# A gated linear recurrence in runs of 16 tokens: two chains of 8 joined by one product, with six of the levels in a TensorE loop

### What is the reference?

```python
# B = 8 sequences, T = 512 tokens, D = 128 = H * M (8 heads of 16)
h = _layernorm(x) * (1 + ca) + sa                # sa, ca, ga, sb, cb, gb from c @ wmod, one row per sequence
hn = _rmsnorm(h, norm_w)
v = (hn @ W_v.T).reshape(B, T, H, M)
gates = softmax((hn @ W_a.T).reshape(B, T, H, M, M + 1), axis=-1)
a0, A = gates[..., 0], gates[..., 1:]            # A: a 16 x 16 matrix per head and token
def step(state, inp):                            # the recurrence, 512 steps
    At, ut = inp                                 # ut = a0 * v
    new = einsum('bhij,bhj->bhi', At, state) + ut
    return (new, new)
x = x + ga * (h + h_out @ W_out.T)               # h_out: the states of all steps
h2 = _layernorm(x) * (1 + cb) + sb
logits = h2 @ router_weight.T + router_bias      # top 4 of 8, softmax over them -> combine
gate, up = split(einsum('nd,ejd->nej', h2, gate_up_proj) + bias, 2)
gate = minimum(gate, 7); up = clip(up, -7, 7)
act = (up + 1) * gate * sigmoid(1.702 * gate)
x = x + gb * sum_e combine[:, e] * (act_e @ down_proj_e.T + down_bias_e)
```

### What does the change do?

Runs become 16 tokens, 32 in all. A run is two chains of 8: for each chunk of 128 tokens the chains x = 0 (first halves of the 8 runs) and x = 1 (second halves) go through levels 1 to 7, 36 matmuls a unit (four of them put the inputs into PSUM with the identity, in place of GpSimd's addition, and the other 32 accumulate onto them), and then one joining product of 36 matmuls makes the whole run's matrix. The last result of the right chain is padded by ScalarE and turned by VectorE for this. The matrices of a level and its inputs are written to one tile and copied by a DMA inside SBUF (`fetch`) into one of three fixed slots, so that levels 2 to 7 of a chunk can be a loop of two passes over three levels; level 1 has a slot of its own. The loop reads factors from fixed tiles, and GpSimd copies each of them to its place among the gates (`archive`). Tokens within a chunk are laid out level by level. The state ahead of each chain is spread over a diagonal by GpSimd and multiplied on TensorE by a matrix that marks equal heads (`choose`), in place of GpSimd's three picking operations; the right chain's start is the filled-in end of the left chain.

Beside this, GpSimd takes over the clamp of `up` and multiplies the output weights, the down weights and the first residual by the gates ahead of their use, so VectorE's gated sums and final additions go away (TensorE adds the residuals with the identity, ScalarE copies them out). The router's bias enters as a product with a row of ones. Banks and the order of every engine's list are new; TensorE does levels 2 to 7 of a chunk without other work between them.

```diff
-RUN = 8
-PART = 64
-NPART = T // PART
-RUNS = PART // RUN
-LEVELS = RUN - 1
+
+RUN = 16
+HALF = 64
+RUNS = P // RUN
+DEPTH = RUN // 2
+LEVELS = DEPTH - 1
 PAD = 2 * M
 WIDE = 2 * M1
 QUADS = P // PAD
+MATS = RUNS * PAD
+STEP = MATS + RUNS
+FACT = RUNS * M1
 
 TURNS = ((1, 4), (4, 8))
 NT = len(TURNS)
 NPAD = 2
 NB = 3
 
-
-UNITS = [
-    (0, 1), (0, 2), (0, 3), (1, 1), (0, 4), (1, 2), (0, 5), (1, 3), (0, 6), (1, 4), (2, 1), (0, 7),
-    (2, 2), (1, 5), (2, 3), (3, 1), (1, 6), (2, 4), (3, 2), (1, 7), (2, 5), (3, 3), (4, 1), (2, 6),
-    (3, 4), (4, 2), (2, 7), (3, 5), (4, 3), (3, 6), (5, 1), (4, 4), (5, 2), (3, 7), (4, 5), (5, 3),
-    (6, 1), (4, 6), (5, 4), (6, 2), (4, 7), (5, 5), (6, 3), (7, 1), (5, 6), (6, 4), (7, 2), (5, 7),
-    (6, 5), (7, 3), (6, 6), (7, 4), (6, 7), (7, 5), (7, 6), (7, 7),
+SLOTS = 3
+FIRST_SLOT = SLOTS
...
+        mats = sb("mats", [P, 2, LEVELS, 2, STEP])
+        slot = sb("slot", [P, SLOTS + 1, 2, STEP])
+        factor = sb("factor", [P, SLOTS, 2, FACT])
+        pad_last = sb("pad_last", [P, RUNS, PAD])
+        mat_last = sb("mat_last", [P, RUNS, PAD])
+        whole = sb("whole", [P, NCH * RUNS, 2, M1])
+        states = sb("states", [P, NCH * RUNS + 1, 2, M1])
+        ends = sb("ends", [P, NCH * RUNS + 1])
...
-        def step_bank(k):
-            return ps[:, k % 2 * BANK:k % 2 * BANK + RUNS * M1].rearrange("p (c k) -> p c k", k=M1)
-
-        def dn_bank(k):
-            return ps[:, (2 + k % 2) * BANK:(2 + k % 2) * BANK + D]
+        def step_bank(x):
+            return ps[:, (5 + x) * BANK:(5 + x) * BANK + FACT].rearrange("p (r k) -> p r k", k=M1)
...
+            def fetch(c, l):
+                part = 0 if l < TURNS[1][0] else 1
+                sp.wait_ge(turned_ok, NT * (2 * c + 1) + part + 1)
+                sp.wait_ge(u_ok, 2 * (2 * c + 2))
+                at = FIRST_SLOT if l == 1 else (l - 2) % SLOTS
+                if l > 1 + SLOTS:
+                    before = units_done(c, l - SLOTS)
+                elif c:
+                    before = units_done(c - 1, 1 if l == 1 else l + SLOTS)
+                else:
+                    before = 0
+                if before:
+                    sp.wait_ge(step_ps[0], before)
+                    sp.wait_ge(step_ps[1], before)
+                sp.dma_start(slot[:, at, :, :], mats[:, c % 2, l - 1, :, :]).then_inc(slot_full[at], 16)
+
+
...
+            def fold_dn(k):
+                pool.wait_ge(sign_step, SIGNS)
+                pool.wait_ge(in_dn, 32)
+                part = dn[:, 2 * k:2 * k + 2, :, :].rearrange("p e q d -> p (e q) d")
+                nc.gpsimd.tensor_tensor(part, part, gb_alpha[:, :].unsqueeze(1).broadcast_to([P, 2 * KI, D]), ALU.mult
+                                        ).then_inc(dn_ok, 1)
+
...
-            def add_inputs(h, l):
-                pool.wait_ge(step_ok, UNIT_AT[h, l] + 1)
-                pool.wait_ge(u_ok, 2 * (h + 1))
-                g, u = gates_of(h), runs_of(u_sb, h)
-                nc.gpsimd.tensor_tensor(g[:, :, l, 0], g[:, :, l, 0], u[:, :, l], ALU.add).then_inc(step_u_ok, 1)
-
...
+                c, x = divmod(h, 2)
+                pool.wait_ge(norm_ok[x], c + 1)
+                pool.wait_ge(v_ok, c + 1)
+                if c >= 2:
+                    pool.wait_ge(step_ps[0], units_done(c - 2, LEVELS))
+                    pool.wait_ge(step_ps[1], units_done(c - 2, LEVELS))
+                g, v = gates_of(h), levels_of(v_sb, h)
+                nc.gpsimd.tensor_tensor(g[:, 0, :, 0], g[:, 0, :, 0], v[:, 0, :], ALU.mult).then_inc(u_ok, 1)
+                nc.gpsimd.tensor_tensor(mats[:, c % 2, :, x, MATS:STEP], g[:, 1:DEPTH, :, 0], v[:, 1:DEPTH, :], ALU.mult
+                                        ).then_inc(u_ok, 1)
+
+
+            def archive(c, l):
+                pool.wait_ge(step_ps[0], units_done(c, l + 1))
+                pool.wait_ge(step_ps[1], units_done(c, l + 1))
+                to = gates[:, c * P:(c + 1) * P, :].rearrange("p (x l r) k -> p x l (r k)", x=2, r=RUNS)[:, :, l, :]
+                nc.gpsimd.tensor_copy(to, factor[:, (l - 1) % SLOTS, :, :]).then_inc(kept[(l - 1) % SLOTS], 16)
+
...
+            def diag(c, x):
+                if c:
+                    pool.wait_ge(chosen_ps[x], c)
+                else:
+                    pool.wait_ge(mask_set, 1)
+                if x == 0:
+                    pool.wait_ge(scan, 2 * (RUNS * c + RUNS - 2) + 1)
+                    state = ends[:, RUNS * c:RUNS * (c + 1)]
+                else:
+                    pool.wait_ge(y_ok[0], c + 1)
+                    state = yt[:, c * P:(c + 1) * P].rearrange("p (r l) -> p l r", l=RUN)[:, DEPTH - 1, :]
+                nc.gpsimd.tensor_tensor(spread[:, x, :, 1:M1], state.unsqueeze(2).broadcast_to([P, RUNS, M]),
+                                        mask[:, 1:M1].unsqueeze(1).broadcast_to([P, RUNS, M]), ALU.mult
+                                        ).then_inc(spread_ok[x], 1)
+
...
+            def clamp_up(m, e):
+                k = m * E + e
+                pool.wait_ge(up_ok, k + 1)
+                nc.gpsimd.tensor_scalar(up[:, k % NB, :], up[:, k % NB, :], 1.0 + LIMIT, 1.0 - LIMIT, ALU.min, ALU.max
+                                        ).then_inc(clamp_ok, 1)
...
+            def step_out(c, x, l):
+                act.wait_ge(step_ps[x], units_done(c, l))
+                kept_before = 2 * c + (l - 1) // SLOTS
+                if kept_before:
+                    act.wait_ge(kept[(l - 1) % SLOTS], 16 * kept_before)
+                nc.scalar.activation(factor[:, (l - 1) % SLOTS, x, :].rearrange("p (r k) -> p r k", k=M1), step_bank(x), ACT.Copy
+                                     ).then_inc(factor_ok[x], 1)
+
+            def last_left(c):
+                act.wait_ge(step_ps[0], units_done(c, LEVELS))
+                nc.scalar.activation(gates_of(2 * c)[:, DEPTH - 1, :, :], step_bank(0), ACT.Copy).then_inc(left_ok, 1)
+
+            def last_right(c):
+                act.wait_ge(step_ps[1], units_done(c, LEVELS))
+                if c:
+                    act.wait_ge(turn_last_ok, c)
+                nc.scalar.activation(pad_last[:, :, 0:M], step_bank(1)[:, :, 1:M1], ACT.Copy, scale=even)
+                nc.scalar.activation(pad_last[:, :, M:PAD], step_bank(1)[:, :, 1:M1], ACT.Copy, scale=odd).then_inc(right_ok, 1)
+                nc.scalar.activation(gates_of(2 * c + 1)[:, DEPTH - 1, :, :], step_bank(1), ACT.Copy).then_inc(right_ok, 1)
+
+            def whole_out(c):
+                act.wait_ge(pair_ps, c + 1)
+                at = slice(c * RUNS, (c + 1) * RUNS)
+                nc.scalar.activation(whole[:, at, 0, :], step_bank(0), ACT.Copy, scale=even)
+                nc.scalar.activation(whole[:, at, 1, :], step_bank(0), ACT.Copy, scale=odd).then_inc(whole_ok, 1)
+
+            def choose_out(c, x):
+                act.wait_ge(chosen_ps[x], c + 1)
+                if c:
+                    act.wait_ge(terms_ok[x], c)
+                nc.scalar.activation(chosen[:, x, :, :].rearrange("p r k -> p (r k)"), bank_of(("chosen", c, x))[:, 0:FACT], ACT.Copy
+                                     ).then_inc(chosen_ok[x], 1)
+
...
+            def turn_last(c):
+                dve.wait_ge(right_ok, 2 * c + 1)
+                if c:
+                    dve.wait_ge(pair_ps, c)
+                nc.vector.transpose(mat_last[:, :, :].rearrange("p r m -> p (r m)"), pad_last[:, :, :].rearrange("p r m -> p (r m)")
+                                    ).then_inc(turn_last_ok, 1)
 
...
-            def fill_terms(h):
-                dve.wait_ge(chosen_ok, h + 1)
-                if h:
-                    dve.wait_ge(y_ok, h)
-                nc.vector.tensor_tensor(terms[:, :, :, :], gates_of(h)[:, :, 0:LEVELS, :],
-                                        chosen[:, h % 2, :, :].unsqueeze(2).broadcast_to([P, RUNS, LEVELS, M1]), ALU.mult
-                                        ).then_inc(terms_ok, 1)
...
+            def fill_terms(c, x):
+                n = DEPTH if x == 0 else DEPTH - 1
+                dve.wait_ge(chosen_ps[x], c + 1)
+                if c:
+                    dve.wait_ge(y_ok[x], c)
+                if x == 0:
+                    dve.wait_ge(left_ok, c + 1)
+                    for s in range(SLOTS):
+                        dve.wait_ge(kept[s], 16 * (2 * c + 2))
+                state = bank_of(("chosen", c, x))[:, 0:FACT].rearrange("p (r k) -> p r k", k=M1)
+                nc.vector.tensor_tensor(terms[:, x, 0:n, :, :], gates_of(2 * c + x)[:, 0:n, :, :],
+                                      state.unsqueeze(1).broadcast_to([P, n, RUNS, M1]), ALU.mult).then_inc(terms_ok[x], 1)
+
+            def fill_states(c, x):
+                n = DEPTH if x == 0 else DEPTH - 1
+                dve.wait_ge(terms_ok[x], c + 1)
+                to = yt[:, c * P:(c + 1) * P].rearrange("p (r l) -> p l r", l=RUN)[:, x * DEPTH:x * DEPTH + n, :]
```

(210 more changed lines are left out.)

1192 lines of the change are left out of this document (565 added, 627 removed).

### What does the profiler show before the change?

The page is one execution under the profiler, slowest core; times in us unless marked ns, Lnnn a source line. Parts: engine busy times, 40 slices in busy tenths (PEclk is TensorE's granted clock), DMA queues, the critical chain, the costliest instruction groups (busy, mean ns, idle before and its releaser), DMA issues. The chain is left out here.

```text
span 207.1 us, 9554 instructions; the slowest of 8 cores (203.9 to 207.1 us)
## 1 busy us (share of the span) xinstructions
PE 140.3 (68%) x4164; PEld 128.6 (62%) x4164; DVE 143.9 (70%) x457; ACT 98.2 (47%) x284; POOL 49.2 (24%) x115
## 2 busy tenths in 40 slices
PE   0297399759455345455346458799988599788993
PEld 0096299649345345355345456799977589676983
DVE  1347399999466727387706736756899889999665
ACT  2222868966255233356116112184555175636970
POOL 2320000442102002451001415350252126121300
PEclk9999969966655555555555555555999969999999
DMA  3998000000000000000000000000000000000000
GB/s 91 274 305 303 21 0 8 3 3 3 8 3 8 3 3 6 3 3 6 3 3 6 3 3 6 5 3 5 3 0 5 13 0 0 13 4 0 2 16 13
DMA packets 2937, 6.01 MB, mean 29 GB/s; under 512 B 968, under 2 KB 2128, under 8 KB 2640
## 3 DMA queue, kind: packets, MB, share of 16 engines
q1 hardware_dynamic: 2464, 5.34, 8.3%
q10 hardware_dynamic: 432, 0.07, 0.2%
HBM read 5.14 MB, written 0.26 MB: 26 GB/s over the span
## 5 line engine op out<-in xcount | busy, mean ns | idle before, releaser
L1235 PE MATMUL ps<-gates,turned 32*32 32x17 f32 x3584 | 52.5, 205 | 42.6 <-issue 39.6
L1235 PEld LDWEIGHTS ps<-gates,turned 32*32 32x32 f32 x3584 | 48.8, 143 | 46.9 <-issue 42.3
L1281 PE MATMUL ps<-h2t,gu_sb 128*128 128x128 f32 x256 | 38.4, 307 | 0.6 <-ACT sg L482 0.4
L447 ACT ACTIVATE gates<-ps 128x136 f32<-128x136 f32 x48 | 13.7, 286 | 50.0 <-PE ps L1235 50.0
L1281 PEld LDWEIGHTS ps<-h2t,gu_sb 128*128 128x128 f32 x256 | 35.2, 218 | 1.7 <-ACT sg L482 1.3
L311 POOL TENSOR_TENSOR gates<-gates,u_sb 128x8 f32<-128x8 f32 x48 | 14.0, 293 | 73.9 <-ACT gates L447 73.7
L691 DVE STREAM_TRANSPOSE turned<-pad 128x768 f32<-128x768 f32 (+1 forms) x16 | 17.5, 1103 | 17.5 <-ACT pad L440 17.5
L478 ACT ACTIVATE up<-ps,bgu 128x128 f32<-128x128 f32 x64 | 20.5, 381 | 17.1 <-DVE hid L803 9.8
L1293 PE MATMUL ps<-dn_sb,hid 128*128 128x128 f32 x128 | 20.1, 291 | 3.5 <-DVE hid L803 1.8
L482 ACT ACTIVATE sg<-ps,bgu 128x128 f32<-128x128 f32 x64 | 20.8, 394 | 0.0
L1293 PEld LDWEIGHTS ps<-dn_sb,hid 128*128 128x128 f32 x128 | 16.7, 196 | 5.7 <-DVE hid L803 3.2
(11 more groups left out here) (100 smaller groups left out, 186.5 us busy)
## 6 DMA issues: line engine op xcount, KB each, us to landing
gu_sb<-gu SPq DMA_DIRECT2D x1, 2048.0 KB, 13.1
wl_sb<-wl SPq DMA_DIRECT2D x3, 384.0 KB, 6.8
dn_sb<-dn SPq DMA_DIRECT2D x1, 1024.0 KB
sg<-wmod SPq DMA_DIRECT2D x1, 256.0 KB, 8.1
out<-res SPq DMA_DIRECT2D x4, 64.0 KB, 1.6
x_sb<-x SPq DMA_DIRECT2D x1, 192.0 KB, 4.2
sg<-wmod SPq DMA_DIRECT2D x1, 128.0 KB, 3.6
cst_sb<-cst ACTq DMA_DIRECT2D x1, 65.0 KB, 4.0
```

What stands on the lines that cost most here:

```text
L447: nc.scalar.activation(gates_of(h)[:, :, l, :], step_bank(k), ACT.Copy).then_inc(step_ok, 1)
L1235: last = nc.tensor.matmul(step_bank(k)[rows, c, :], turned[rows, h, c, l - 1, :], left_of[rows, c, l - 1, :], start=True, stop=True)
L1281: last = nc.tensor.matmul(bank[:, q * P:(q + 1) * P], gu[:, e, q * P:(q + 1) * P], h2t[:, m % 2, :], start=True, stop=True)
```

### How fast was the old version?

| | before |
|---|---|
| median time, 3 runs | 209.91 us (209.62 to 210.27) |
| span of the profiled execution, slowest core | 207.1 us (cores 203.9 to 207.1) |
| TensorE matmul busy, count | 140.3 us, x4164 |
| VectorE busy, count | 143.9 us, x457 |
| ScalarE busy, count | 98.2 us, x284 |
| GpSimd busy, count | 49.2 us, x115 |
| DMA queue "q8 instruction" over the span | 33 packets, 0.54 MB |

### Faster or slower?

The edit cost 5.2% of the run time.

The changed kernel takes 220.9 us (median of 5 runs, 220.31 to 221.64) against 209.91 us (5 runs, 209.62 to 210.27). The ratio is 1.0515, 95% interval 1.0492 to 1.0537: slower by 5.2%, where 187 us had been forecast. In some executions the cores of one die run slower at a lower granted clock; each ratio here compares executions without this, so it can differ a little from the quotient of the two medians.

A forecast was written before the change was run, and what follows sets the result against it. TensorE's unit list, held back by instruction supply, was taken to set the pace mid-kernel. Expert start near 105 us, 64 us of experts and 14 us of chunk 3 end near 184; plus 2.8 us gives 187 us, range 176 to 204.

The forecast's parts named there:

- the recurrence takes 76 us in place of 108: TensorE's levels over four chunks: some 19 us a chunk with pair and hand-overs, about 76 us instead of 108.
- the experts start near 105 us: Start of the expert stage: first expert work near 105 us instead of 133.
- 2160 matmuls instead of 3584: TensorE's recurrence: 60 products of 36 matmuls, 2160, replace 56 units of 64, 3584.
- 30 ns a record: TensorE's small matmuls: 30 ns each with standstills, so a level of two units takes 2.2 us, seven levels 15 us.
- Instruction supply as the limit: Middle of the kernel: TensorE's unit list sets the pace; 127 matmuls run 2.10 us between standstills of 1.6 to 1.8 us.
- a body that stays loaded: Loop over levels: a matmul costs 17 ns, copies or slot transfers bound a level near 2 us, little more gained.
- forecast at 14 us: Last chunk's recurrence inside the experts' stage: holds expert work up by some 14 us in which little else runs.
- where 15 were counted: Seven levels of a chunk on TensorE at 2.2 us each: 15 us, some 19 us with pair and hand-overs.
- The 64 us for the experts: Expert stage: 64 us of expert work after a start near 105 us, apart from 14 us for chunk 3.
- a floor of 50 us on ScalarE: Expert stage: ScalarE needs two halves each of 381 and 394 ns, 1.55 us an expert, 50 us for 32.
- The estimate of 1.3 us for a clamp or a factor copy on GpSimd: GpSimd's new work: about 1.3 us each, under the pace of an expert or level, leaving GpSimd nearly full.
- The way named to the other side: Loop: slot transfer, GpSimd copies and refetches make a level 4 us, 28 levels 112 us; 218 us with slow clamp; slower 0.10.

### Why was the prediction wrong?

The prediction said: TensorE's list of small matmuls sets the pace and instruction supply holds it back; the change cuts those matmuls from 3584 to 2160, so the recurrence takes 76 us in place of 108; the experts start near 105 us; ScalarE, VectorE and GpSimd stay below the pace; 187 us. Measured were 220.9 us against 209.9.

**The main cause: TensorE's list sets the time, and the change makes it longer, by more than its loop gives back.** TensorE has 4964 matmul records after the change and 4164 before, and is busy 160.4 us in place of 140.3; its standstills for instructions shrink only from 45.5 to 32.8 us. Of this, the four identity products at the head of each of the 60 products are 480 records, and with them taken out (inputs of later tokens left out of the result) the kernel fell from 1.0515 to 1.0094 of the time before, 8.8 us. With the joining product taken out as well, so that 3584 product records are left as in the kernel before, it took 0.979 of that time (0.9676 to 0.9905). So the extra product records cost 1.0515 - 0.979 = 0.0725, or 15 us, the waits of the joining product among them. The rest of the account: with 3584 product records and the loops written out the new arrangement takes 20 us more than the kernel before, and the loops give back 24 us; 15 + 20 - 24 is the loss of 11 us.

**The step that failed: the count.** "2160 matmuls instead of 3584" set the 36 matmuls of a product, as the program writes them, against the 64 records of a unit in the trace. A float32 matmul leaves two records, so a product has 72 and the change goes from 3584 up to 4320. The prediction's own price, 30 ns a record, would have given 60 x 72 x 30 ns = 130 us of recurrence in place of 108, slower by 22 us unless the loop helps. The row of the unit matmuls in the page before would have shown it: 56 units of 8 runs and 4 quadrants are 1792 matmuls in the program and x3584 in the row.

**Instruction supply as the limit: right, and the loop was priced far too low.** Before, 127 matmul records with their weight loads ran in 2.10 us and 1.6 to 1.8 us of standstill followed, 22 such standstills in all, 39.6 us. In the changed kernel the loop's first pass stops in the same way and the second pass, 432 records, does not stop for instructions once; the jump back costs 0.28 us. The prediction named this case, a body that stays loaded, and expected "little more" of it. Written out in all four chunks the kernel took 242.6 us, 1.1604 of the time before, with 30 such stops and 55.1 us in place of 15 and 32.8 us: the loop is worth 23 us. The Trainium skill, "Runtime: NRT & Kernel Launch", section "Instruction fetch mechanics", says that TensorE's instruction memory holds 128 KiB, or 2048 instructions, filled in blocks of 16 KiB or 256 instructions; the traces agree, since a stop comes about every 128 records with their 128 loads, and a body of 432 records and 432 loads runs again without one. The same section warns that a taken branch outside a window of two blocks costs a fetch; on TensorE this jump goes back over more than three blocks and shows none, and the measurement decides.

**The last chunk inside the experts' stage: forecast at 14 us, measured at 22.5.** The prediction had these levels hold up the expert work. During them ScalarE is busy 5.7 us and VectorE 5.2. This looked like the main cause and was not shown to be: with those levels spread among the expert products, one at a time, the kernel took 1.0786 of the time before, and with the same loop merely written out in place 1.0713; the intervals overlap. Spreading filled 7.3 us of instruction standstills and lost it again, 3.9 us to new waits and 1.9 us to busy time; the 1.5 us between the two profiled spans is less than the spread of repeated runs (222.50 to 225.04 us for the kernel with the loop written out). In both places the levels lengthened the stage alike; other orders were not tried.

**The expert stage began at 120.3 us, not 105, and its own work took 74.3 us, not 64.** A chunk's levels took 20.5 to 23.6 us where 15 were counted. Between chunks 1 and 2 come the two choices, the joining product and the projection, 8.9 us with 3.9 us of TensorE work, because each waits for VectorE or GpSimd and nothing else stands in the list: 1.9 us for the spread states, 2.6 us for the filled-in states. The timeline of the kernel after there:

```profile
88.90 0.81 PE L1400 MATMUL ps<-spread,cst_sb 128*128 128x136 f32 x2
90.18 0.29 PE L1354 MATMUL ps<-gates,cst_sb 32*32 32x8 f32 x8 [0.47 <-DVE mat_last L964]
...
93.23 0.82 PE L1400 MATMUL ps<-spread,cst_sb 128*128 128x136 f32 x2 [1.90 <-POOL spread L454]
96.67 0.77 PE L1413 MATMUL ps<-wo_sb,yt 128*128 128x128 f32 x2 [2.62 <-DVE yt L999]
```

The 64 us for the experts were built on a floor of 50 us on ScalarE. Without the last chunk's levels the stage took 74.3 us, as long as before (73.8), and TensorE was busy 65.6 us of it; its two expert products alone are 38.9 and 20.8 us. The three terms together are the miss in the span: 15.3 us of later start, 8.5 us of last chunk and 10.3 us of experts lie between 183 us (105 + 14 + 64) and 217.1.

**What the new arrangement costs beside the records of the products.** With 3584 product records and the loops written out, that is, count and code form of the kernel before, the kernel still took 1.0959 (1.0845 to 1.1074) of its time, 20 us more. TensorE is busy 10.1 us longer there. Its rows in the changed kernel name new work: choices 4.8 us, the router's bias 1.9 and the second residual 2.3 us, and a warm-up of 5.3 us near the start, 16 products whose result nobody reads. The warm-up is busy time that shows no cost: TensorE is through with the products behind it, those of the modulation, at 18.5 us, and at 18.8 us in the kernel before. Standstills for instructions are 7.7 us longer, mostly because each is longer: 26 stops of 2.0 us on average against 25 of 1.8 us. In the kernel before, logits stood between the units in the early part, and it had done 3328 of 3584 records when the experts began; the kernel with 3584 records and no loops had done 2688 at the same moment (132.3 against 133.3 us). Which of the new pieces costs how much was not tested one by one. The loop then gives back 1.0959 - 0.979 = 0.117, 24 us.

**GpSimd and VectorE: sized too high or off the path.** The prediction had GpSimd nearly full. The estimate of 1.3 us for a clamp or a factor copy on GpSimd was three times too much: 417 ns for 128x256 and 467 ns for 128x272, GpSimd busy 63.1 us in all. The Trainium skill, "GPSIMD Engine Reference", section "Engine selection", calls operations with one input roughly line-rate on GpSimd; the clamp's 417 ns stand beside 287 ns on VectorE before, so the trace agrees in order of size only. VectorE lost 12.9 us of busy time, 8.0 us of it among the experts, and the experts' stage without the last chunk's levels did not get shorter (74.3 against 73.8 us), since TensorE and not VectorE was the engine to wait for.

**The way named to the other side did not happen either.** It had slot transfers and GpSimd copies holding the loop at 4 us a level, and 218 us. A level of two products took 3.2 us (twice 1.58). The transfers landed in 2.5 us (median of 28) and TensorE waited for them once, 1.8 us. The outcome was slower by another mechanism, and that 218 us lie near the measured 220.9 is luck.

**The clock explains little.** Expert matmuls take nearly as long as before in sum: 38.9 against 38.4 us for the first and 20.8 against 20.1 us for the second product, although stretches at 0.5 of full clock (1.2 GHz) lie elsewhere now; the small matmuls of the chains take 207 ns on average against 205.

### What carries over to other kernels?

Count work in one unit: compare records of the trace with records, and derive the new count from the old row (a float32 matmul of the program is two records here) before multiplying by a duration. Where TensorE's list sets the time, moving additions into it as identity products costs its full price (18 ns a record, 8.8 us here) even if it relieves GpSimd. A loop around small matmuls can be worth much where straight-line code waits for instructions, so price it from the standstills of the row: here the loops saved 15 stops, 22 us in all, although the first pass of each still stops.

### What was not expected of the hardware?

- A jump back in TensorE's loop over 864 instructions showed 0.28 us of idle time and no standstill for instructions in the pass behind it, while straight-line code of the same kind stopped for 1.6 to 2.5 us about every 256 instructions.
- Expert matmuls between the products hide such stops: 30.8 us of them with the last chunk's levels spread among the experts against 38.1 us with the same levels in one piece; the time did not fall with them.
- Products in the loop ran at 13.6 ns a record at a granted clock of 0.5 (72 records in 0.98 us); at the start of the last chunk's first pass one followed the other after 0.67 us (starts at 152.19 and 152.86), 9.3 ns a record, at a granted clock of 1.0.
- A 264 KB copy inside SBUF by DMA landed in 2.5 us, median of 28.
